# An attention and expert kernel: PSUM as two rings, one for each reader, with the activation read from PSUM

**Trace summary.** The page is one execution under the profiler, slowest core; times in us unless marked ns, Lnnn a source line. Parts: engine busy times, 40 slices in busy tenths (PEclk is TensorE's granted clock), DMA queues, the critical chain, the costliest instruction groups (busy, mean ns, idle before and its releaser), DMA issues.

```text
span 727.3 us, 10649 instructions
## 1 busy us (share of the span) xinstructions
PE 540.4 (74%) x3444; PEld 264.0 (36%) x3444; DVE 475.6 (65%) x768; ACT 419.1 (58%) x467; POOL 218.7 (30%) x270
## 2 busy tenths in 40 slices
PE   0847536777788878888888788888788888776674
PEld 0823211122344434443444344434443444341121
DVE  5587764667666776667656766586667666736653
ACT  2525303556577667775767567666666576635552
POOL 3427757400031133213311332032312331243234
PEclk9969755779799999999999999999999999987755
DMA  9717641123223423234232333232351323214403
GB/s 265 206 41 220 182 136 58 42 69 86 71 67 104 110 82 93 82 101 116 76 94 75 104 96 105 73 77 69 95 133 55 94 59 104 66 33 124 117 6 110
DMA packets 69796, 70.82 MB, mean 97 GB/s; under 512 B 15984, under 2 KB 49008, under 8 KB 69744
## 3 DMA queue, kind: packets, MB, share of 16 engines
q1 hardware_dynamic: 65136, 60.65, 30.5%
q0 software_dynamic: 4608, 9.51, 4.0%
HBM read 45.85 MB, written 23.74 MB: 96 GB/s over the span
## 4 chain that ended last, share of the span: by engine, by line
DVE 39%; PE 29%; ACT 12%; issue 11%; SPq 5%; DMA 3%; POOL 1%; ACTq 0%; DVEq 0%; POOLq 0%
DVE neg_max L783 28%; PE ps L929 14%; PE ps L1001 6%; DVE h_f L809 4%; PE ps L989 4%; ACT h_f L627 3%; ACT probs L634 2%; ACT L628 2%; ACT L627 2%; DMA k_rows<-k_split 2%; SPq L380 1%; PE ps L877 1%; SPq L388 1%; SPq L368 1%; PE ps L935 1%
## 5 line engine op out<-in xcount | busy, mean ns | idle before, releaser
L634 ACT ACTIVATE probs<-ps 128x1024 f32<-128x1024 f32 x256 | 261.8, 1023 | 248.1 <-PE ps L935 248.1
L783 DVE TENSOR_REDUCE neg_max<-ps 128x2 f32<-128x1024 f32 x256 | 312.3, 1223 | 118.5 <-PE ps L929 115.9
L929 PE MATMUL ps<-k_rot,q_stack 32*128 32x512 f32 x512 | 139.9, 543 | 132.0 <-DVE neg_max L783 105.8
L1001 PE MATMUL ps<-probs,v_pair 128*32 128x512 f32 x1024 | 158.6, 696 | 1.1 <-ACT probs L634 1.1
L929 PEld LDWEIGHTS ps<-k_rot,q_stack 32*128 32x128 f32 x512 | 52.2, 197 | 285.4 <-DVE neg_max L783 218.3
L935 PE MATMUL ps<-q_stack,k_rot 32*128 32x512 f32 x512 | 140.9, 546 | 4.0 <-ACT probs L634 3.9
L543 POOL DMA_INDIRECT y_tokens<-y_rows,y_ids x80 | 78.2, 977 | 33.5 <-issue 18.3
L976 PE MATMUL ps<-x_cols,scratch 128*128 128x256 f32 x320 | 87.3, 396 | 0.0
L989 PEld LDWEIGHTS ps<-scratch,h_f 128*128 128x128 f32 x640 | 77.8, 202 | 22.2 <-issue 22.2
L989 PE MATMUL ps<-scratch,h_f 128*128 128x128 f32 x640 | 81.6, 288 | 0.0
L552 POOL TENSOR_TENSOR att<-att,o_tmp 128x128 f32<-128x128 f32 x31 | 14.9, 480 | 193.7 <-DVE o_tmp L801 193.5
(11 more groups left out here) (101 smaller groups left out, 388.3 us busy)
## 6 DMA issues: line engine op xcount, KB each, us to landing
scratch<-in_w_experts SPq DMA_DIRECT2D x80, 256.0 KB, 2.6
x_slots<-pads SPq DMA_DIRECT2D x20, 260.0 KB, 6.9
x_rows<-x_slots SPq DMA_DIRECT2D x20, 260.0 KB, 3.2
q_stack<-q_rows SPq DMA_DIRECT2D x128, 36.0 KB
q_rows<-q_split SPq DMA_DIRECT2D x16, 256.0 KB
b_rows<-in_b_experts SPq DMA_DIRECT2D x40, 64.0 KB, 3.5
xs<-in_x SPq DMA_DIRECT2D x8, 256.0 KB, 4.1
k_rows<-k_split SPq DMA_DIRECT2D x16, 128.0 KB
```

The lines of the kernel that those rows point to most:

```text
L634: A.activation(probs[:, 4 * (c % 2) + j:4 * (c % 2) + j + 2, :], ps[:, 2:4, :], ACT.Exp, scale=SCALE)\
L783: V.tensor_reduce(neg_max[:, u % 2, 4 * j + c:4 * j + c + 5:4], ps[:, bank:bank + 2, :], AX.X, ALU.max, negate=True).then_inc(max_ready, 1)
L929: T.matmul(ps[:, max_bank(i) + j - j0, :], q_stack[r, u % 4, P * c:P * (c + 1)], k_rot[r, u // 2 % 3, :], start=True, stop=True).then_inc( ...
L1001: ins = T.matmul(ps[32 * j:32 * j + 32, 4, :], v_pair[:, u // 2 % 2, c, VW * j:VW * j + 32], probs[:, 4 * (c % 2) + j, :], start=(c == 0), ...
```

**Starting point.**

| what | us |
|---|---|
| median of 3 runs (731.85 to 734.86) | 732.2 |
| profiled execution | 729.14 |
| its span | 727.3 |
| busy over the span: TensorE / VectorE / ScalarE / GpSimd | 540.4 / 475.6 / 419.1 / 218.7 |
| busy in the stretch 200 to 560 us (15 blocks): TensorE / VectorE / ScalarE | 295.46 / 247.22 / 240.66 |
| bias added to the hidden tiles by VectorE (line 809), 80 instructions | 54.2 |
| begin of the scores after one block's result product, and ten slots later | 400.28, 424.40 |
| mean granted TensorE clock, of 1: whole span / 200 to 560 / 672 to 727 | 0.881 / 0.98 / 0.58 |

**Task.**

```python
xn = _layernorm(x)                       # x: 8 batches, 512 tokens, 128 wide, float32
# attention: 16 heads of width 8, 8 key/value heads, in each of 8 batches
q, k, v = xn @ Wq, xn @ Wk, xn @ Wv
scores = einsum('bsnd,btnd->bnst', q4, k4) * scale
probs = softmax(scores, axis=-1)
a_dot = einsum('bnst,btnd->bsnd', probs, v4)
num = elu(q) @ memory; den = elu(q) @ memory_norm; a_mem = num / den
s = a_dot * (1 - w) + a_mem * w          # w = sigmoid(memory_weight)
# experts: 8 of them, hidden size 512, two for each token
topk_values, topk_indices = top_k(xn @ router_w.T, 2); topk_weights = softmax(topk_values)
h1 = gelu(einsum('bth,efh->btef', xn, w1) + b1)
expert_outputs = einsum('btef,ehf->bteh', h1, w2) + b2
g = silu(sum(expert_outputs[topk_indices] * topk_weights))
out = x + s * g
```

**Change tried.** The eight PSUM banks are dealt out anew. Banks 0 to 3 are a ring of two pairs for every tile that VectorE reads: maxima, turned maxima, outputs, results. Banks 4 to 6 are a ring of three single banks for every tile that ScalarE reads: the scores of the exp (one bank each), the turned token rows, the hidden tiles. Bank 7 holds the sums. `readers()` numbers the tiles in program order, and one pair of semaphores for each reader counts filled and freed tiles. The exp is one instruction for each tile of 512 columns. GELU reads the hidden tiles from PSUM with the bias, in eight pieces of 256 columns, all in the slot after the block began, with a small GELU before them and a small exp behind. The result product is made by 128 tokens, in slots 2, 4, 6 and 8 of its own block, each part copied out by VectorE. The loads of the second expert weights start some slots earlier, and the first loads of queries and keys are issued from slot -2 on.

```diff
 def hidden_at(k):
-
-    for f in range(FT):
-        n = block_at(k, 2 + 2 * f)
+    return block_at(k, 1)
+
+
+def result_at(k):
+
+    for q in range(4):
+        n = block_at(k, 2 + 2 * q)
         if n is not None:
-            return n, f
+            return n, q
     return None
...
+def readers():
+
+    vector, scalar = {}, {}
+    for k in range(-LEAD, LAST):
+        if has_pair(k + LEAD):
+            vector["maxima", k + LEAD] = len(vector)
+        if has_pair(k):
+            for j in range(2):
+                scalar["exp", 2 * k + j] = len(scalar)
+        u = unit_at(k, -3)
+        if u is not None:
+            vector["turned maxima", u] = len(vector)
+        u = unit_at(k, 9)
+        if u is not None:
+            vector["output", u] = len(vector)
+        n = block_at(k, 0)
+        if n is not None:
+            scalar["rows", n] = len(scalar)
+        n = hidden_at(k)
+        if n is not None:
+            for f in range(FT):
+                scalar["hidden", n, f] = len(scalar)
+        nq = result_at(k)
+        if nq is not None:
+            vector["result", *nq] = len(vector)
+    return vector, scalar
+
+
+VECTOR, SCALAR = readers()
+
+
+def vector_bank(*item):
+
+    return 2 * (VECTOR[item] % 2)
+
+
+def scalar_bank(*item):
+
+    return 4 + SCALAR[item] % 3
...
             for k in range(2):
                 sp.wait_ge(rows_stored[k], 16 * ROW_STORES * BATCH // 2)
-            load_keys(1)
-            for u in range(2, 4):
-                load_queries(u)
-            load_keys(2)
             for k in range(-LEAD, LAST):
+                if k == -2:
+                    load_keys(1)
+                    load_queries(2)
                 slot(k)
...
-                n = gelu_at(k)
+                if has_pair(k):
+                    c = k // 2
+                    for t in (2 * k, 2 * k + 1):
+                        act.wait_ge(scalar_full, SCALAR["exp", t] + 1)
+                        if t % 4 == 0 and c >= 2:
+                            act.wait_ge(pv_psum, c - 1)
+                        A.activation(probs[:, t % 8, :], ps[:, scalar_bank("exp", t), :], ACT.Exp, scale=SCALE)\
+                         .then_inc(scalar_free, 1)
+                n = block_at(k, 0)
                 if n is not None:
...
-                    A.activation(h, h, ACT.Gelu).then_inc(gelu_ready, 1)
+                    act.wait_ge(scalar_full, SCALAR["rows", n] + 1)
+                    if n >= 1:
+                        act.wait_ge(scalar_full, SCALAR["hidden", n - 1, FT - 1] + 1)
+                    A.copy(x_cols[:], ps[:, scalar_bank("rows", n), :]).then_inc(scalar_free, 1)
+                n = hidden_at(k)
+                if n is not None:
+                    A.activation(warm[:, 0:1], eps[:], ACT.Gelu)
+                    if n >= 2:
+                        act.wait_ge(vector_full, VECTOR["result", n - 2, 3] + 1)
+                    for f in range(FT):
+                        act.wait_ge(scalar_full, SCALAR["hidden", n, f] + 1)
+                        for h in range(2):
+                            r = slice(HS * h, HS * (h + 1))
+                            ins = A.activation(h_f32[:, n % 2, f, r], ps[:, scalar_bank("hidden", n, f), r], ACT.Gelu,
+                                               bias=bias[:, n % 2, h, f:f + 1])
+                        ins.then_inc(scalar_free, 1)
                     A.activation(warm[:, 0:1], eps[:], ACT.Exp)
...
-                    if i % 8 == 0 and u >= 2:
-                        dve.wait_ge(mt_psum, u - 1)
...
                     V.tensor_reduce(neg_max[:, u % 2, 4 * j + c:4 * j + c + 5:4], ps[:, bank:bank + 2, :], AX.X, ALU.max,
-                                    negate=True).then_inc(max_ready, 1)
+                                    negate=True).then_inc(vector_free, 1)
...
-                nf = hidden_at(k)
-                if nf is not None:
-                    n, f = nf
-                    dve.wait_ge(h_psum, 4 * n + f + 1)
-                    if f == 0 and n >= 2:
-                        dve.wait_ge(y_psum, n - 1)
-                    V.tensor_tensor(h_f32[:, n % 2, f, :].rearrange("p (h s) -> p h s", h=2),
-                                    ps[:, 6 + f % 2, :].rearrange("p (h s) -> p h s", h=2),
-                                    bias[:, n % 2, :, f:f + 1].to_broadcast([P, 2, HS]), ALU.add).then_inc(h_ready, 1)
-                n = result_at(k)
-                if n is not None:
-                    dve.wait_ge(y_psum, n + 1)
-                    if n >= 1:
+                                    ALU.mult).then_inc(vector_free, 1)
+                nq = result_at(k)
+                if nq is not None:
+                    n, q = nq
+                    dve.wait_ge(vector_full, VECTOR["result", n, q] + 1)
+                    if q == 0 and n >= 1:
                         dve.wait_ge(y_stored, 64 * n)
-                    V.tensor_tensor(y_rows[:].rearrange("p (h q) d -> p h q d", h=2),
-                                    ps[:, 7, :].rearrange("p (h q d) -> p h q d", h=2, q=2),
-                                    b2_rows[:, n % 2].unsqueeze(2).to_broadcast([P, 2, 2, DM]), ALU.add).then_inc(y_ready, 1)
+                    V.tensor_tensor(y_rows[:, q, :], ps[:, vector_bank("result", n, q), 0:DM], b2_rows[:, n % 2, q // 2, :],
+                                    ALU.add).then_inc(vector_free, 1)
...
                                        memb[:], start=True, stop=True)
                     ins.then_inc(mem_psum, 1)
+            def free_vector(*item):
+
+                if VECTOR[item] >= 2:
+                    pe.wait_ge(vector_free, VECTOR[item] - 1)
+
+            def free_scalar(*item):
+
...
@@ -913,82 +946,70 @@
                         pe.wait_ge(k_in[i // 16 % 3], (i // 48 + 1) * ROWS_IN)
...
-                    elif i >= 2:
-                        pe.wait_ge(max_ready, i - 1)
+                    free_vector("maxima", i)
                 if has_pair(k):
                     if k % 8 == 0:
                         pe.wait_ge(m_rows, 32 * (k // 8 + 1))
-                    if k >= 1:
-                        pe.wait_ge(p_ready, k)
+                    free_scalar("exp", 2 * k + 1)
                 if has_pair(i):
                     u, c, j0 = pair_at(i)
+                    bank = vector_bank("maxima", i)
                     for j in (j0, j0 + 1):
                         r = slice(32 * j, 32 * j + 32)
-                        T.matmul(ps[:, max_bank(i) + j - j0, :], q_stack[r, u % 4, P * c:P * (c + 1)],
-                                 k_rot[r, u // 2 % 3, :], start=True, stop=True).then_inc(s_psum, 1)
+                        ins = T.matmul(ps[:, bank + j - j0, :], q_stack[r, u % 4, P * c:P * (c + 1)],
+                                       k_rot[r, u // 2 % 3, :], start=True, stop=True)
+                    ins.then_inc(vector_full, 1)
                 if has_pair(k):
                     u, c, j0 = pair_at(k)
                     for j in (j0, j0 + 1):
                         r = slice(32 * j, 32 * j + 32)
-                        T.matmul(ps[:, 2 + j - j0, :], k_rot[r, u // 2 % 3, P * c:P * (c + 1)],
-                                 q_stack[r, u % 4, :], start=True, stop=True).then_inc(st_psum, 1)
+                        T.matmul(ps[:, scalar_bank("exp", 2 * k + j - j0), :], k_rot[r, u // 2 % 3, P * c:P * (c + 1)],
+                                 q_stack[r, u % 4, :], start=True, stop=True).then_inc(scalar_full, 1)
...
-                pe.wait_ge(max_ready, 8 * (u + 1))
-                if u >= 2:
-                    pe.wait_ge(o_ready, u - 1)
-                T.transpose(ps[0:16, 5, 0:P], neg_max[:, u % 2, :], ident).then_inc(mt_psum, 1)
+                pe.wait_ge(vector_free, VECTOR["maxima", 8 * u + 7] + 1)
+                free_vector("turned maxima", u)
+                T.transpose(ps[0:16, vector_bank("turned maxima", u), 0:P], neg_max[:, u % 2, :], ident).then_inc(vector_full, 1)
...
-                if n >= 1:
-                    pe.wait_ge(h_ready, 4 * n - 1)
+                free_scalar("rows", n)
...
             def hidden(n, f):
                 if f == 0:
                     pe.wait_ge(w1_in[n % 2], PART_IN * (n // 2 + 1))
-                    pe.wait_ge(x_cols_ready, n + 1)
-                elif f == 1:
-                    if n >= 1:
-                        pe.wait_ge(h_ready, 4 * n)
-                    if n >= 2:
-                        pe.wait_ge(y_ready, n - 1)
-                else:
-                    pe.wait_ge(h_ready, 4 * n + f - 1)
+                    pe.wait_ge(scalar_free, SCALAR["rows", n] + 1)
+                free_scalar("hidden", n, f)
                 for h in range(2):
                     r = slice(HS * h, HS * (h + 1))
-                    ins = T.matmul(ps[:, 6 + f % 2, r], w1[:, n % 2, h, P * f:P * (f + 1)], x_cols[:, r], start=True, stop=True)
-                ins.then_inc(h_psum, 1)
-
-            def result(n):
-
-                pe.wait_ge(gelu_ready, n + 1)
```

(92 more changed lines are left out.)

49 lines of the change are left out of this document (13 added, 36 removed).

**Outcome.** Faster: a run takes 5.7% less time than it did.

The changed kernel takes 690.46 us (median of 4 runs, 688.01 to 692.35) beside 732.03 us before (727.91 to 734.86): the ratio is 0.943, 95% interval 0.938 to 0.949. The profiled execution has a span of 688.2 us where that of before was 727.3, so 39.1 us went.

What follows compares the result with a forecast made beforehand. TensorE, running in order, was taken to be held by its two readers, VectorE and ScalarE. Twenty blocks save 16 us and some 55 steps without expert work 18 us, together 34 us: 698 us, 8 times in 10 within 670 to 724.

Steps and rivals of the forecast that it cites:

- the mechanism of the plain step: Plain step: maxima alternate between bank pairs, so TensorE's 0.55 us of writing the next banks hides behind VectorE's reduction.
- the first loop: Plain step before: VectorE reduces 1.24 us, TensorE then writes two banks in 0.55 us while VectorE waits; 1.85 us.
- a quarter of the product would close it again for one step: Block steps: a result tile between two maxima takes one ring slot, so the next maxima again wait for the reduction.
- from 1.85 to about 1.5 us, 18 us: Some 55 steps without expert work: each falls from 1.85 to about 1.5 us, saving 18 us together.
- 0.8 us less: One block of ten steps: 23.3 us after the change, 0.8 us less; twenty blocks save 16 us.
- the starting value: One block of ten steps before the change, taken as 24.1 us.
- That long step: Once per block before: table load 1.28 us, GELU 1.91 us, then result product, 4.40 us, both readers starved.
- GELU with its successor: GELU step and the next: about 8.7 us, with two table loads, four GELUs of 0.74 us, scores and first exps.
- The other eight steps: Rest of each block: eight steps at 1.6 to 1.85 us, each holding sums (1.06 us) or a product quarter (1.1 us).
- 1.0 us for the turned tiles: Term in the sum for one block: turned tiles add 1.0 us.
- The product spread over the readers' waits: Block steps: a quarter of the product (1.1 us) lies within steps of 1.6 to 1.85 us; the product's overlap is about 50 us.
- The rival, ScalarE's added time exposed, 741 us: ScalarE's added 59 us (38 in exps, 21 in GELUs) all exposed, only product overlap regained: 741 us; chance of slower 0.08.

**Why the prediction came out as it did.**

The prediction said 698 us (670 to 724) and the kernel took 690.46, 5.7% less than before. The direction and the range held, and the mechanism of the plain step held. That the total came so near is partly luck: a gain of 7 to 9 us at the start that had no term made up for a gain in each block that did not come. By the two traces the 39.1 us are 9.0 at the stall at the start, 17.2 in steps without expert work, 12.4 between slots 21 and 231, where the blocks lie, and 0.4 ahead of all.

**The main cause.** A step of the pipeline had two closed loops, TensorE's scores with VectorE's reduction (1.85 us) and with ScalarE's exps, and the change opens both, so that a short step becomes 1.43 us, which is TensorE's own work (scores and sums). Both openings are needed. With the loop through VectorE closed again, the rest of the change kept, the kernel took 754.1 us, 3.3% more than before the change; with only the loop through ScalarE closed, 753.2 us, also 3.3% more. Either costs some 63 us or more beside the full change, since the steps go back to 1.86 or 1.80 us whichever loop is left, where they were 1.85 before the change. With the first of these the 18 blocks in the middle took 25.75 us each, 1.9 more than before the change: about so much more does the expert work cost in its new place, and the open loops give it back. The prediction named the first loop, and also that a quarter of the product would close it again for one step: such a step is 1.82 us. It said nothing of the second loop, which, once the exp is cut in two, would hold the step at 1.80 us.

**The stall at the start: missed.** The prediction had no term for the moved loads. Before, 24 loads in SyncE's queue, 8.2 us of issue, stood ahead of the two stores of the turned maxima, and TensorE waited 10.69 us once. With the loads moved alone the old kernel took 721.3 us beside 728.5, ratio 0.989 (0.984 to 0.993). It was a line of the diff, and the chain before gave that queue 5%.

**Steps without expert work, "from 1.85 to about 1.5 us, 18 us": the step was right, the sum nearly.** They take 1.49 us on average (14.9 us for ten, slots 231 to 241). Slots 1 to 21 and 231 to the end gave 17.2 us. Part of this is TensorE's clock: before, 1.2 GHz was granted for 75 us between 76 and 190 us of the span, in the changed kernel for 41 us in the same stretch. For slots 1 to 21 the steps at 2.4 GHz (1.85 and 1.49 us) would give 7.2 us of the 9.2, an estimate. The Trainium skill, "TensorE: Matmul & The Clock Gate", section "What's actually happening", says that the clock is held at 1.2 GHz by default and released to 2.4 by activity; the trace agrees as far as the two levels go, and the kernel that keeps TensorE busier has more of the higher one (76% busy at a mean of 0.928, beside 74% at 0.881).

**"0.8 us less" for each block, 16 us: the step that failed.** The 18 blocks in the middle went from 23.82 to 23.79 us each. The forecast was 23.3 after 24.1, so 0.3 of the missing 0.8 us lies in the starting value and 0.5 in the sum. The starting value was one block, read between 400.28 and 424.40 us; in it TensorE had 1.2 GHz for 3.4 us (417.9 to 421.3), and its long step took 6.78 us where most take 6.05. That long step was also read as GELU and then the product; the product, that of the block before, starts at 420.07 us, while GELU runs from 419.24 to 421.15, so the two overlapped already.

In the sum, GELU with its successor takes 8.5 us (forecast 8.7) where no unit ends in it. The other eight steps, without what turned tiles add, take 13.0 us (forecast 1.6 to 1.85 each, so about 13.6): 1.43 us the short ones, 1.82 those with a quarter. The mis-sized term is "1.0 us for the turned tiles", which measures 2.2 (1.6 in the steps that follow, 0.6 at the ends of units). Where a unit's maxima or outputs are turned in a step that also holds a quarter of the product, on average 1.5 times in a block, the quarter is the second tile behind that slot's own maxima in a ring of two and has to wait until VectorE has reduced them: such a step is 2.91 us, 1.09 above the 1.82 without the turned tile. Before, it was 2.24, 0.4 above a plain step, twice in a block. And in five of twenty blocks the unit ends in the GELU slot, ScalarE copies the sums only behind the second table load, and the step behind is 5.7 us, 2.8 more; with the copy moved ahead of GELU the two steps together fell from 11.2 to 10.05 us, and the kernel took 687.5 us, not told apart from the changed one.

Beside the kernel before, GELU with its successor grew from 8.37 to 9.12 us on average over the 18 blocks, and the other eight steps fell from 15.45 to 14.67: the one pays for the other.

The 12 us that slots 21 to 231 did give are not a cheaper block. Before, ten slots at the start had no GELU yet and the last ten held two products; the change put each block's work into its own ten slots and left ten plain ones at 1.5 us. How the 12 us divide between these steps, the last product that had stood alone (a step of 7.04 us) and the clock of 1.2 GHz around it is not shown by a run.

**The product spread over the readers' waits: no effect.** The prediction had a quarter of the product lie in steps of 1.6 to 1.85 us. With the whole product in one slot the kernel took 693.2 us (ratio to before 0.949, 0.945 to 0.953, against 0.943, 0.938 to 0.949), and 18 blocks took 429.1 us against 428.3. What a quarter adds to an odd step the whole adds at once.

**The rival, ScalarE's added time exposed, 741 us: did not come.** ScalarE gained 41 us of busy time, not 59: the exps 16 in place of 38, since two of 512 columns take 1.09 us together beside 1.02 for one of 1024, and the GELUs 26 in place of 21 (3.16 us for eight pieces, 0.395 each, beside the 0.37 estimated). With both table loads of each block taken away, by exp in place of GELU, the kernel took 672.4 us: 1.05 us of the 2.57 in each block were on the path, all in the steps behind GELU, while the GELU step stayed at 5.52 us, TensorE's scores, sums and hidden tiles. The Trainium skill, "ScalarE: Activation LUTs", section "What ACT_TABLE_LOAD costs", states about 1283 ns for a load and another 1380 ns of draining with every switch. The load agrees (1.28 us in the rows); the second part does not show in this trace, where the load starts 0.03 us after the exps (405.36 + 1.08) and the next activation 0.01 us after the load (407.76 behind 406.47 + 1.28), and the measured time is the one used here.

Left open: what GELU straight from PSUM is worth by itself, in place of VectorE's bias and one GELU of 2,048 columns. It was not tried alone. The changed kernel with both loops closed was not run either, so that opening one alone brings nothing is read from the steps (1.86 and 1.80 us beside 1.85) and not from a time.

**What to carry to other kernels.**

When one engine in program order feeds two readers, list all loops of a step (writer with each reader, and the writer's own work) and give the step the longest; opening one of two nearly equal loops leaves the step to the other, so price them together, and do it for each kind of step. Then count the rare steps with the same care as the plain ones: here the gain of four or five short steps in a block was given back by the one or two steps in which a turned tile and a quarter of the product met, and by GELU's successor. And read every queue's order at the start: two small stores behind 24 loads had cost 7 to 9 us, about a fifth of the whole gain.

**What the runs showed of the hardware that was not expected.**

TensorE's clock differs from run to run of nearly the same instructions. Slots 1 to 21 hold no expert work. The changed kernel, the one with the whole product and the one with the copy of the sums first have the same program there, and took 35.4, 44.1 and 34.5 us; a stretch at 1.2 GHz that began at about 84 us of the span lasted until 121.5, 149.4 and 118.0 us. That is up to 9.6 us, more than one per cent of the whole, so a difference of that size between two single profiles says nothing until the clock of the stretch has been compared.

Closing one loop also went with a lower clock in the middle, where TensorE was nearly always at 2.4 GHz: with the loop through ScalarE closed the mean granted clock fell from 0.928 to 0.877, and steps in the short stretches at 1.2 GHz took 2.1 to 2.6 us in place of 1.8. That is part of why that kernel took 753 us where 722 had been expected.
